# A graph network's edge stage: blocks cut into three sub-blocks, a moving one-hot of 1050 columns, resident one-hots of src mod 125, fp32 edge sums

## The chip, the cores and the metric

The kernel runs on one NeuronCore of a Trainium2 chip. A core has engines that each work through their own list of instructions: TensorE (PE, matrix products into PSUM), VectorE (DVE), ScalarE (ACT), GpSimd (POOL) and SyncE (SP, which here only issues DMAs). They wait for one another through semaphores. The metric is the device time of one execution in microseconds; the median of several runs counts.

## What is computed

Four graph layers work on 3125 nodes with 256 features and 50,000 edges that are sorted by their target, `dst`. The edges are the same in all four, and only the third uses edge features (64 per edge). The stage in question prepares what the layers need of the edges:

```
agg_count[s, d] = number of edges with src = s and dst = d     # 3125 x 3125
deg[d]          = number of edges with dst = d
e_sum[d]        = sum over edges into d of relu(ea @ ee_w1 + ee_b1)   # 256 wide
```

In the reference these are hidden in `segment_sum(h[src] * norm, dst)` (the sum over edges is a product with the count matrix), in the attention layers' segment maxima (which need to know where the count is zero) and in

```
e   = relu(ea @ ee_w1 + ee_b1) @ ee_w2 + ee_b2
agg = segment_sum(x[src] + e, dst)
```

where the second product is done after the sum.

## The kernel before

The program runs stage by stage, with a barrier between any two: `stage_windows`, `stage_edges`, then the layers. The change touches the first two, and two loads of the sums later on.

The 3125 nodes are 25 blocks of 125. The 50,000 edges are 400 tiles of 125, taken as 200 pairs. As `dst` is sorted, a block of targets meets a contiguous run of pairs, its window. `stage_windows` (L66) finds the 25 windows: the smallest and largest `dst` of each pair, compared with each block's limits. They go to DRAM and back to one partition, from where each engine loads its loop bounds into registers (`next_window`, L210).

`stage_edges` (L164) loops over the blocks and inside over the pairs of the block's window; every engine has its own copy of the loop. For a pair and for each of its two tiles:

- SP loads the pair's edge features, `ea` (L256). There are two slots; a load waits for the load before it and for the last reader of its slot.
- ACT splits the features into a high and a low f16 part (`f_hilo`, `f_low`, L376, L377), DVE subtracts for the low part (L316), PE does the first edge product (four matmuls, L425 and L427), ACT takes the Relu (`r_hi`, L385) and DVE the remainder (`r_lo`, L338).
- DVE makes two one-hot matrices with `is_equal`: `dst_hot` (125 edges x 125 targets of the block, L334) and `src_hot` (125 edges x all 3125 sources, padded to 3200, L335).
- PE multiplies them, 25 matmuls per tile (L445): `src_hot`'s 128 columns of one source block are the stationary operand, `dst_hot` the moving one. The 25 results of 128 x 125 lie side by side in seven banks of PSUM and are summed there over the block's pairs.
- PE adds the edges' values into `esum` with four matmuls (L451, L453): `sum_hot`, a copy of `dst_hot`, times `r_hi` and `r_lo`. A column of ones beside `r_hi` gives the degree.

At a block's end ACT and DVE copy the 25 results to `a_out` (L394, L351, L353), DVE copies the degree and the sum (L354, L355), and PE zeroes the banks with seven matmuls (L438), the first of them waiting for the copies. POOL stores `a_out`, `e_out` and, later, `m_out` (L275, L276, L281). `m_out`, the mask of empty entries, is made by DVE from `a_out` one block late (`masks`, L319).

The order of an engine's work is the order in which it is written; there is no scheduler. The loop of a pass is, on PE:

```
for i in range(2):
    pe.wait_ge(s_hot, t * 2 + (i + 1))
    for c in range(NB):
        mm = pe.matmul(chunk(c), src_hot[:, i, c, :], dst_hot[:, i, :], ...)
pe.wait_ge(s_rlo, t + 1)
pe.wait_ge(s_sumhot, t + 2)
```

The input `x` of the layers (`xs`, 3 MB) is loaded by SP at the head of the stage (L245), ahead of the first `ea`.

Of the kernel before, what the change touches and what calls it, by code (L numbers as in the profile page):

```python
# [21 lines left out]
P = 125  # L22
# [9 lines left out]
CENTER = 1562  # L32
# [33 lines left out]
def stage_windows(nc, k, dst):  # L66
# [5 lines left out]
    with ExitStack() as ctx:  # L72
# [6 lines left out]
        ones = sb("ones_w", [H, NB], F32)  # L79
        blk_lo = sb("blk_lo", [NB, 1], F32)  # L80
        blk_hi = sb("blk_hi", [NB, 1], F32)
        pair_id = sb("pair_id", [NB, 2, H], F32)
        meets = sb("meets", [NB, 2, H], F32)
        cand = sb("cand", [NB, 2, 2, H], F32)
        lohi = sb("lohi", [NB, 2], F32)
        lohi_i = sb("lohi_i", [NB, 2], I32)
        s_in, s_tab, s_diag, s_row, s_win, s_out = (sem(x) for x in (
            "w_in", "w_tables", "w_diag", "w_rows", "w_windows", "w_out"))
        rows = k.ps[0:NB, 0, 0:4 * H].rearrange("p (s h) -> p s h", s=4)
        with nc.Block() as block:  # L90
            @block.sync
            def _(sp):
                sp.dma_start(pairs_i[:], dst.rearrange("(p a e) -> p a e", a=2, e=2 * P)).then_inc(s_in, 16)
                sp.wait_ge(s_win, 1)
                sp.dma_start(k.windows_dram, lohi_i[:]).then_inc(s_out, 16)
                sp.wait_ge(s_out, 16)
                sp.dma_start(k.windows[:, 0:2 * NB], k.windows_dram.rearrange("b s -> (b s)")[None, :]).then_inc(s_out, 16)
                sp.wait_ge(s_out, 32)

            @block.gpsimd  # L100
            def _(pool):

                pool.memset(k.src_iota[:], 9999.0)
                pool.drain()
                pool.iota(k.src_iota[:, :, 0:P], pattern=[[P, NB], [1, P]], base=-CENTER, channel_multiplier=0,
                          allow_small_or_imprecise_dtypes=True)
                pool.iota(k.dst_iota[:], pattern=[[1, P]], base=0, channel_multiplier=0,
                          allow_small_or_imprecise_dtypes=True)
                pool.iota(blk_lo[:], pattern=[[0, 1]], base=0, channel_multiplier=P,
                          allow_small_or_imprecise_dtypes=True)  # L110
                pool.iota(blk_hi[:], pattern=[[0, 1]], base=P, channel_multiplier=P,
                          allow_small_or_imprecise_dtypes=True)
                pool.iota(pair_id[:], pattern=[[1, 2], [2, H]], base=1, channel_multiplier=0,
                          allow_small_or_imprecise_dtypes=True)
# [7 lines left out]
            def _(dve):  # L122
                dve.memset(ones[:], 1.0)
                dve.memset(k.windows[:, 2 * NB:], 0)
# [10 lines left out]
                dve.drain().then_inc(s_diag, 1)  # L135
                dve.wait_ge(s_row, 1)
                dve.tensor_scalar(meets[:], rows[:, 2:4, :], blk_lo[:, 0:1], None, ALU.is_ge)
                dve.drain()
                dve.scalar_tensor_tensor(meets[:], rows[:, 0:2, :], blk_hi[:, 0:1], meets[:], ALU.is_lt, ALU.mult)
# [13 lines left out]
                dve.drain().then_inc(s_win, 1)  # L153

# [9 lines left out]
def stage_edges(nc, k, srcT, dstT, eaT, ee_w1, ee_b1, x):  # L164
# [7 lines left out]
    B_HI, B_LO = EDIM, 96  # L172
    with ExitStack() as ctx:
        sb, sem = sb_of(nc, ctx), sem_of(nc, ctx)
        ids_i = sb("ids_i", [P, 2, 2 * NPAIR], I32)
        src_f = sb("src_f", [P, 2 * NPAIR], F32)
        dst_f = sb("dst_f", [P, 2 * NPAIR], F32)
        dst_blk = sb("dst_blk", [P, P], F16)
        src_hot = sb("src_hot", [P, 2, NB, PAD], F16)
        dst_hot = sb("dst_hot", [P, 2, P], F16)  # L180
        sum_hot = sb("sum_hot", [P, 2, P], F16)
# [6 lines left out]
        r_hi = sb("r_hi", [P, 2, D + 1], F16)  # L188
        r_lo = sb("r_lo", [P, 2, D], F16)
        zero = sb("zero_e", [P, 512], F16)  # L190
        a_out = sb("a_out", [128, N], F16)
        m_out = sb("m_out", [128, N], BF16)
        e_out = sb("e_out", [P, D], F32)
        s_ids, s_w, s_set, s_store, s_mstore = (sem(x) for x in ("e_ids", "e_w", "e_set", "e_store", "e_mstore"))

        s_ea, s_fhi, s_flo, s_mlp, s_rhi, s_rlo, s_hot, s_acc, s_out_a, s_out_v, s_free, s_masks, s_mfree = (sem(x) for x in (
            "e_ea", "e_fhi", "e_flo", "e_mlp", "e_rhi", "e_rlo", "e_hot", "e_acc", "e_out_a", "e_out_v", "e_free", "e_masks",
            "e_mfree"))
        s_used = [sem("e_used0"), sem("e_used1")]
        s_sumhot = sem("e_sumhot")  # L200

        s_seen, s_ready = sem("e_seen"), sem("e_ready")
        s_x = sem("e_x")
        mlp = k.ps[0:P, 7, :].rearrange("p (i f) -> p i f", i=2)
        esum = k.ps[0:P, 6, 128:128 + D + 1]

        def chunk(c):
            return k.ps[:, c // 4, (c % 4) * P:(c % 4 + 1) * P]

        def next_window(eng, regs, b):  # L210

            for n, reg in enumerate(regs):
                eng.reg_load(reg, k.windows[0:1, 2 * b + n:2 * b + n + 1] if isinstance(b, int)
                             else k.windows[0:1, bass.ds(b * 2 + n, 1)])
# [6 lines left out]
        def window(eng, regs, b):  # L221
# [3 lines left out]
            next_window(eng, regs, b + 1)  # L225
# [7 lines left out]

        with nc.Block() as block:
            @block.sync
            def _(sp):
                sp.dma_start(ids_i[:, 0], srcT).then_inc(s_ids, 16)
                sp.dma_start(ids_i[:, 1], dstT).then_inc(s_ids, 16)
# [5 lines left out]

                sp.dma_start(k.xs[:], x.rearrange("(b p) d -> p b d", p=P)).then_inc(s_x, 16)  # L245
# [3 lines left out]
                with sp.Fori(0, NB) as b:  # L249
                    lo, hi = window(sp, regs, b)  # L250
                    with sp.Fori(lo, hi) as j:
                        t = sp.snap(done)
                        sp.wait_ge(s_flo, t + 1)
                        sp.wait_ge(s_fhi, t * 2 + 2)
# [4 lines left out]

                t = sp.snap(done)  # L260
                sp.wait_ge(s_flo, t + 1)
                sp.wait_ge(s_fhi, t * 2 + 2)
                sp.wait_ge(s_ea, t * 16 + 16)
                sp.dma_start(ea[:, bass.ds(t % 2, 1)].rearrange("p a e -> p (a e)"), eaT[:, 0:2 * P]).then_inc(s_ea, 16)
                sp.wait_ge(s_ea, t * 16 + 32)
                sp.sem_inc(s_seen, 1)
                sp.wait_ge(s_x, 16)

            @block.gpsimd
            def _(pool):  # L270
                with pool.Fori(0, NB) as b:
# [14 lines left out]
            def _(dve):  # L286
# [40 lines left out]
                def body(b, first=False):  # L327
# [18 lines left out]
                    if not first:  # L346
                        masks(b - 1)
# [1447 lines left out]
```

## Time and profile before

| | |
|---|---|
| median of 3 runs | 3477.25 us (3476.47 to 3478.52) |
| the profiled execution, its own time | 3476.9 us |
| its span in the profile | 3475.2 us |
| PE, DVE, ACT, POOL busy | 3016.4, 2525.6, 1374.4, 72.3 us |
| mean granted clock of PE | 0.957 of full speed |

The span goes from the first instruction to the last; the execution's own time is a little longer. Busy times are sums over stages of different kinds, so they do not say what bounds a stage. A matmul's duration is its latency; matmuls overlap, and what one costs is the distance between two starts. An fp32 matmul shows as two records. Times of single instructions below are in us from the start of the span.

### The profile page before, as it was taken

To read this page: it belongs to the slowest core of one execution; us is meant where nothing else is said; L and a number is where in the kernel's file an instruction comes from. 1 tells how busy PE (TensorE), PEld (TensorE's weight loads), DVE (VectorE), ACT (ScalarE), POOL (GpSimd) and SP (SyncE) were. 2 spreads that over 40 slices of the span, in tenths; PEclk is the share of its full clock that TensorE was granted. 3 is DMA by queue.
4 is the path that set the end of the run, shared out by engine and by line. 5 is a ranking of instruction groups with operands and counts; after the bars stand their busy time and mean duration, and the time that the engine had idled before them with its cause. 6 is when DMAs were issued, how large, how long until landed. Compare 5 with 4: busy or idle time off the path is not lost. (4 is left out here: it accounts for less than half of the span.)

```text
span 3475.2 us, 70545 instructions
## 1 busy us (share of the span) xinstructions
PE 3016.4 (87%) x23266; PEld 2387.2 (69%) x23267; DVE 2525.6 (73%) x4932; ACT 1374.4 (40%) x2721; POOL 72.3 (2%) x91
## 2 busy tenths in 40 slices
PE   3999999999959999977889697999995899878885
PEld 3999998888836565645767465676663677656664
DVE  4999999999922222248998444777776899679995
ACT  1333333333310000015556212666664566545553
POOL 0000000000000000000000000100000000000000
PEclk9999999999979999988999898999997899989997
DMA  1112222232333333324331452100001542144311
GB/s 60 35 45 72 72 72 91 91 103 97 106 135 120 108 119 114 120 72 157 121 101 37 135 166 79 19 0 0 0 0 55 184 123 90 48 144 128 112 55 37
DMA packets 188113, 297.63 MB, mean 86 GB/s; under 512 B 27024, under 2 KB 166535, under 8 KB 188040
## 3 DMA queue, kind: packets, MB, share of 16 engines
q1 hardware_dynamic: 179640, 253.53, 23.7%
q0 software_dynamic: 8400, 43.21, 3.3%
q8 instruction: 36, 0.59, 0.1%
q14 instruction: 37, 0.30, 0.0%
HBM read 248.73 MB, written 47.96 MB: 85 GB/s over the span
## 5 line engine op out<-in xcount | busy, mean ns | idle before, releaser
L1267 PE MATMUL ps<-h_att,t_p 125*125 125x257 f32 x3750 | 858.3, 387 | 101.0 <-DVE t_p L1224 82.0
L1267 PEld LDWEIGHTS ps<-h_att,t_p 125*125 125x125 f32 x3750 | 687.6, 189 | 263.9 <-DVE t_p L1224 144.3
L445 PE MATMUL ps<-dst_hot,src_hot 125*128 125x125 f16 x11150 | 653.4, 218 | 1.0
L445 PEld LDWEIGHTS ps<-dst_hot,src_hot 125*128 125x128 f16 x11150 | 633.5, 97 | 15.6 <-DVE src_hot L335 12.5
L335 DVE TENSOR_SCALAR src_hot<-src_iota,src_f 125x3200 f16<-125x3200 f16 x446 | 466.8, 1047 | 0.0
L1121 ACT ACTIVATE t_e<-t_rrow,q 125x625 f32<-125x625 f32 x375 | 306.0, 816 | 345.7 <-DVE t_x L1212 338.6
L385 ACT ACTIVATE r_hi<-ps 125x512 f16<-125x512 f32 x223 | 134.7, 604 | 532.2 <-PE ps L427 532.2
L1224 DVE SCALAR_TENSOR_TENSOR t_p<-t_x,t_counts 125x625 f32<-125x625 f32 x375 | 302.1, 806 | 37.9 <-PE ps L1267 26.2
L1212 DVE TENSOR_TENSOR t_x<-t_e 125x625 f32<-125x625 f32 x375 | 301.2, 803 | 37.3 <-ACT t_e L1123 33.3
L660 PE MATMUL ps<-parts_a,a_ring 125*125 125x512 f16 x1250 | 282.6, 383 | 47.9 <-DMA g_bias<-in_L_gnn_b 47.9
L1123 ACT ACTIVATE t_e<-t_rrow,q_slope 125x625 f32<-125x625 f32 x375 | 300.6, 802 | 0.0
L727 DVE TENSOR_TENSOR g_z<-ps,g_z_lo 125x256 f32<-125x256 f32 x75 | 31.8, 424 | 334.3 <-ACT g_z_lo L695 334.3
L660 PEld LDWEIGHTS ps<-parts_a,a_ring 125*125 125x125 f16 x1250 | 172.3, 138 | 147.5 <-DMA g_bias<-in_L_gnn_b 48.6
L1150 DVE SCALAR_TENSOR_TENSOR m_qmax<-m_masks,q,m_qmax 125x625 f32<-125x625 bf16 x288 | 249.5, 866 | 2.7
L695 ACT ACTIVATE g_z_lo<-ps 125x256 f32<-125x256 f32 x75 | 28.7, 383 | 479.2 <-PE ps L662 479.2
L660 PE MATMUL ps<-parts_c,a_ring 125*125 125x512 f16 x625 | 140.9, 383 | 33.5 <-DMA gi_eps<-in_L_gnn_eps 33.5
L1415 PE MATMUL ps<-mw_hi,m_ut_hi 128*125 128x512 f16 x400 | 154.5, 386 | 12.2 <-ACT m_ut_hi L1495 12.0
L338 DVE SCALAR_TENSOR_TENSOR r_lo<-ps,r_hi 125x512 f16<-125x512 f32 x223 | 153.8, 690 | 0.2 <-ACT r_hi L385 0.2
L1495 ACT ACTIVATE m_ut<-ps,mw_cols 128x125 f32<-128x125 f32 x400 | 145.6, 499 | 21.1 <-PE ps L1406 21.1
L1415 PE MATMUL ps<-mw_lo,m_ut_hi 128*125 128x512 f16 x400 | 153.1, 383 | 0.0
L425 PE MATMUL ps<-w_hi_e,f_hilo 128*125 128x256 f16 x448 | 111.9, 274 | 44.6 <-DVE f_hilo L316 44.6
L660 PE MATMUL ps<-parts_b,a_ring 125*125 125x512 f16 x625 | 141.2, 383 | 6.0 <-DMA g_bias<-in_L_gnn_b 6.0
(237 smaller groups left out, 4042.6 us busy)
## 6 DMA issues: line engine op xcount, KB each, us to landing
a_ring<-a_dram SPq DMA_DIRECT2D x100, 781.2 KB, 4.4
m_masks<-m_dram SPq DMA_DIRECT2D x75, 781.2 KB, 6.2
t_counts<-a_dram SPq DMA_DIRECT2D x75, 781.2 KB, 4.6
ea<-in_eaT SPq DMA_DIRECT2D x224, 125.0 KB, 2.1
a_dram<-a_out POOLq DMA_DIRECT2D x25, 781.2 KB, 4.0
m_dram<-m_out POOLq DMA_DIRECT2D x25, 781.2 KB, 3.7
gi_staged<-in_L_gnn_w SPq DMA_DIRECT2D x10, 512.0 KB, 6.2
xs<-in_x SPq DMA_DIRECT2D x1, 3125.0 KB
```

The lines of the kernel that those rows point to most:

```text
L335: dve.tensor_scalar(src_hot[:, i], k.src_iota[0:P], src_f[:, bass.ds(j * 2 + i, 1)], None, ALU.is_equal).then_inc(s_hot, 1)
L338: dve.scalar_tensor_tensor(r_lo[:], mlp[:], 0.0, r_hi[:, :, 0:D], ALU.max, ALU.subtract).then_inc(s_rlo, 1)
L445: mm = pe.matmul(chunk(c), src_hot[:, i, c, :], dst_hot[:, i, :], start=False, stop=False, skip_group_check=True)
L660: pe.matmul(k.ps[0:P, bank, :], a_ring[0:P, i, c * P:(c + 1) * P], parts[:, c, :], start=(c == 0), stop=False)
L1121: act.activation(e[:, m, 0, :], rrow[:, 0].rearrange("p j n -> p (j n)"), ACT.Exp, bias=k.q[:, c:c + 1])
L1123: act.activation(e[:, m, 1, :], rrow[:, 1].rearrange("p j n -> p (j n)"), ACT.Exp, bias=k.q_slope[:, c:c + 1]).then_inc(s_e, 1)
L1150: dve.scalar_tensor_tensor(qmax[:], chunk(masks, c), k.q[:, c:c + 1], qmax[:], ALU.add, ALU.max).then_inc(s_max, 1)
L1212: dve.tensor_tensor(x[:, c % 2].rearrange("p j n -> p (j n)"), e[:, m, 0, :], e[:, m, 1, :], ALU.max).then_inc(s_x, 1)
L1224: dve.scalar_tensor_tensor(p[:, p_slot(c)], x[:, c % 2], 1.0, chunk(counts, c), ALU.min, ALU.mult).then_inc(s_p, 1)
L1267: mm = pe.matmul(k.ps[0:P, j, 0:D + 1], p[:, p_slot(c), j, :], k.h[:, c, :], start=(c == 0), stop=(c == NB - 1))
L1415: pe.matmul(ps_m[1][:, n, :], ut_hi[:, 0, c, :], part_w[:, c, n * 512:(n + 1) * 512], start=(c == 0 and part_w is w2_hi), stop=False, skip ...
L1495: act.activation(ut_hi[:, 0, c, :] if high else ut[:, l, c, :], ps_u[:, c // 4, c % 4, :], ACT.Relu, bias=cols[:, 2 * l + 1, c:c + 1], sca ...
```

## The change

`stage_windows` gets 75 windows in place of 25: each block is cut into sub-blocks of 42, 42 and 41 targets (`W, SUBS = 42, 3`). It also loads the ids, and it computes three tables that stay in memory: `low_hot`, for each of the 400 tiles the one-hot of `src mod 125` (125 edges x 128); `key`, which is `2600 * (src div 125) + dst` per edge, in two versions with `dst` clipped from above or below; and `t_iota`, unsigned 16-bit, `2600 * c + w` for the 25 source blocks c and 42 targets w. In `stage_edges` the comparison of `t_iota + begin` with an edge's `key` (`begin` is the sub-block's first target) gives `marks`, 125 edges x 1050: a single one where source block and target fit. PE multiplies `low_hot` (stationary) with `marks` (moving), 504, 504 and 42 columns, into three banks. The banks 0 to 2 and 3 to 5 take turns from sub-block to sub-block, bank 6 is the edge product's. The edge sums are fp32: a 42-wide fp32 `dst_hot` times an fp32 `r`. `a_out` and `e_out` have two sides for alternate blocks. The degree is stored with the sums in `e_dram` (257 wide), and SP reads that column back at the stage's end. `xs` is loaded by POOL's queue. The loop over sub-blocks is written out three deep and then in two loops of six sub-blocks, one for each version of `key`.

```diff
-def stage_windows(nc, k, dst):
+def stage_windows(nc, k, dst, srcT, dstT):
...
+                sp.dma_start(ids_i[:, 0], srcT).then_inc(s_ids, 16)
+                sp.dma_start(ids_i[:, 1], dstT).then_inc(s_ids, 16)
...
-                pool.memset(k.src_iota[:], 9999.0)
-                pool.drain()
-                pool.iota(k.src_iota[:, :, 0:P], pattern=[[P, NB], [1, P]], base=-CENTER, channel_multiplier=0,
...
+                def low_ones(first, end):
+
+                    for n in range(first, end):
+                        part = slice(n * LOT, (n + 1) * LOT)
+                        dve.tensor_tensor(k.low_hot[:, part, :], lo_iota[:].unsqueeze(1).to_broadcast([P, LOT, PAD]),
+                                          low[:, part].unsqueeze(2).to_broadcast([P, LOT, PAD]), ALU.is_equal)
...
                 dve.drain().then_inc(s_win, 1)
+                low_ones(0, 2 * NPAIR // LOT)
...
-                sp.dma_start(k.xs[:], x.rearrange("(b p) d -> p b d", p=P)).then_inc(s_x, 16)
...
+                pool.dma_start(k.xs[:], x.rearrange("(b p) d -> p b d", p=P)).then_inc(s_x, 16)
...
+                sp.wait_ge(s_stored, 1)
+                with nc.allow_non_contiguous_dma(reason="one column"):
+                    sp.dma_start(k.deg[:], k.e_dram[:, :, D].rearrange("b p -> p b")).then_inc(s_deg, 16)
...
+                        def marks_of(i):
+                            dve.wait_ge(s_used[i], t + 1)
+                            dve.tensor_scalar(marks[:, i], k.t_iota[:].rearrange("p c w -> p (c w)"), begin, key[:, tile[i]],
+                                              ALU.add, ALU.is_equal).then_inc(s_marks, 1)
+
+                        marks_of(0)
+                        dve.wait_ge(s_fhi, t + 1)
+                        dve.scalar_tensor_tensor(f_hilo[EDIM:128], slot_of(ea[EDIM:128], t), SCALE, f_hilo[EDIM:128], ALU.mult,
+                                                 ALU.subtract).then_inc(s_flo, 1)
+                        marks_of(1)
+                        dve.wait_ge(s_acc, t + 1)
...
+                            hot = dve.tensor_scalar(dst_hot[:, i, :], k.dst_iota[:], begin, k.dst_f[:, tile[i]], ALU.add,
+                                                    ALU.is_equal)
...
+                    with act.Fori(lo, hi) as j:
...
+                        act.wait_ge(s_mlp, t + 1)
+                        act.wait_ge(s_ea, t * 16 + 32)
...
+                        act.wait_ge(s_acc, t + 1)
+                        act.wait_ge(s_mlp, t + 2)
+                        act.activation(r[:, :, 0:D], mlp[:], ACT.Relu).then_inc(s_r, 1)
...
+                    act.wait_ge(s_acc, t + 1)
+                    act.copy(a_out[:, side, 0:2 * HALF, part * W:part * W + wide].rearrange("p (k c) n -> p k c n", k=2),
...
+                    pe.wait_ge(s_out_a, s + 1)
+                    pe.wait_ge(s_out_v, s + 1)
+                    for m, wide in enumerate((HALF * W, HALF * W, 64 + D + 1)):
+                        pe.matmul(k.ps[:, 3 * h + m, 0:wide], zero[:, 0:128], zero[:, 0:wide], start=True, stop=True,
...
+                            pe.wait_ge(s_marks, t * 2 + (i + 1))
+                            hot = k.low_hot[:, bass.ds(j * 2 + i, 1), :].rearrange("p a n -> p (a n)")
+                            for m, (c, end) in enumerate(((0, HALF), (HALF, 2 * HALF), (2 * HALF, NB))):
+                                mm = pe.matmul(k.ps[:, 3 * h + m, 0:(end - c) * W], hot, marks[:, i, c * W:end * W], start=False,
...
+                        pe.wait_ge(s_hot, t + 1)
+                        pe.wait_ge(s_r, t + 1)
+                        for i in range(2):
+                            mm = pe.matmul(esum(h), dst_hot[:, i, :], r[:, i, :], start=False, stop=False,
```

Three places show how the lists of instructions move. First PE, one pass of the pair loop in `stage_edges`, before (`src_hot` and `dst_hot` are the one-hots, `f_hilo`, `f_low` the edge features; an ISA or REGISTER_ALU row is a wait or a register's arithmetic):

```order
L440 UNCONDITIONAL_BRANCH
L441 ISA
L445 MATMUL ps<-dst_hot,src_hot 128x125 x25
L443 REGISTER_ALU
L445 MATMUL ps<-dst_hot,src_hot 128x125 x25
L448 REGISTER_ALU
L449 REGISTER_ALU
L451 MATMUL ps<-r_hi,sum_hot 125x257
```

and the same pass now, from the third of its four feature products (`f_hilo`, `f_low`) on:

```order
L474 MATMUL ps<-w_hi_e,f_hilo 125x256
L475 MATMUL ps<-w_low_e,f_low 125x256
L479 ISA
L482 ISA
L482 MATMUL ps<-marks,low_hot 128x504 x2
L482 MATMUL ps<-marks,low_hot 128x42
L479 REGISTER_ALU
L482 ISA
L482 MATMUL ps<-marks,low_hot 128x504 x2
L482 MATMUL ps<-marks,low_hot 128x42
L485 REGISTER_ALU
L488 MATMUL ps<-r_e,dst_hot 42x257 x2
```

The fifty products of 125 columns are six of up to 504, the four edge sums are two, and the edge product of a pass now stands at its own pass's head, where before it stood at the end of the pass in front.

Second ACT, from a pass to the end of a block, before:

```order
L376 ACTIVATE f_hilo<-ea 128x250
L377 ACTIVATE f_low<-ea 64x250
L381 REGISTER_ALU
L381 COMPARE_AND_BRANCH
L391 ISA
L394 CAST a_out<-ps 128x1000 x2
```

and now, from a pass to the end of a sub-block and into the next:

```order
L429 ACTIVATE r_e<-ps 125x2x256
L430 ISA
L420 COMPARE_AND_BRANCH
L435 ISA
L437 CAST a_out<-ps 128x24x42
L265 ISA
L255 TENSOR_LOAD windows x2
L420 UNCONDITIONAL_BRANCH
L421 ISA
L423 ISA
L425 ISA
L425 ACTIVATE f_hilo<-ea 128x250
```

Before, the features of the next pass were copied in front of the block's end; now the copy of the results and two register loads stand between a sub-block's last Relu and the next features.

Third DVE, where `stage_windows` ends and `stage_edges` begins (`lohi` are the windows), before:

```order
L150 SCALAR_TENSOR_TENSOR lohi<-lohi 25x1
L152 CAST lohi_i<-lohi 25x2
L90 UNCONDITIONAL_BRANCH
L285 UNCONDITIONAL_BRANCH
L287 MEMSET w_in_e 64x256
```

and now:

```order
L195 SCALAR_TENSOR_TENSOR lohi<-lohi 75x1
L197 CAST lohi_i<-lohi 75x2
L143 TENSOR_TENSOR low_hot<-lo_iota,src_low 125x1280 x40
L100 UNCONDITIONAL_BRANCH
L340 UNCONDITIONAL_BRANCH
```

The forty instructions that fill `low_hot` stand between the windows and the edge stage's first instruction.

## Rows read from the trace of the kernel before

**Rows 1.** Busy time by stretch: us; busy of PE, PEld, DVE, ACT, POOL; clock; DMA.

```profile
57.00:954.00 897.00, 866.08 (x13107) 823.97 (x13108) 861.53 (x1706) 308.80 (x717) 50.67 (x71) 1.00 0.24 77
```

**Rows 2.** Order of time, one pass: start, duration (us), engine, line, operation.

```profile
299.85 2.93 PE L445 MATMUL ps<-dst_hot,src_hot 125*128 125x125 f16 x50
...
302.62 0.27 PE L451 MATMUL ps<-r_hi,sum_hot 125*125 125x257 f16 x1
...
303.40 0.27 PE L427 MATMUL ps<-w_low_e,f_low 97*125 97x256 f16 x1
...
303.51 2.93 PE L445 MATMUL ps<-dst_hot,src_hot 125*128 125x125 f16 x50
303.70 0.60 ACT L385 ACTIVATE r_hi<-ps 125x512 f16<-125x512 f32 x1 [2.46 <-PE ps L427]
```

**Rows 3.** Groups by line: count | busy us, mean ns of one | idle before, releaser.

```profile
L335 DVE TENSOR_SCALAR src_hot<-src_iota,src_f 125x3200 f16<-125x3200 f16 x446 | 466.8, 1047 | 0.0
...
L334 DVE TENSOR_SCALAR dst_hot<-dst_blk,dst_f 125x125 f16<-125x125 f16 x446 | 114.4, 257 | 15.9 <-issue 1.2 <-PE ps L445 1.2
...
L316 DVE SCALAR_TENSOR_TENSOR f_hilo<-ea,f_hilo 64x250 f16<-64x250 f16 x224 | 93.5, 417 | 34.1 <-ACT f_low L377 27.2
```

**Rows 4.** Order of time at the end of a block.

```profile
376.18 0.27 PE L427 MATMUL ps<-w_low_e,f_low 97*125 97x256 f16 x1
...
376.38 1.89 ACT L394 CAST a_out<-ps 128x1000 f16<-128x1000 f32 x2 [2.35 <-DVEq L325]
...
379.60 2.94 PE L445 MATMUL ps<-dst_hot,src_hot 125*128 125x125 f16 x50
```

**Rows 5.** Two runs of matmuls in order of time, and one group by line.

```profile
1004.60 5.56 PE L660 MATMUL ps<-parts_a,a_ring 125*125 125x512 f16 x25
...
3019.78 6.88 PE L1267 MATMUL ps<-h_att,t_p 125*125 125x257 f32 x31
...
L1267 PE MATMUL ps<-h_att,t_p 125*125 125x257 f32 x3750 | 858.3, 387 | 101.0 <-DVE t_p L1224 82.0
```

**Rows 6.** Groups by line: a mask of 16-bit data, an int32 cast.

```profile
L324 DVE TENSOR_SCALAR m_out<-a_out 128x3125 bf16<-128x3125 f16 x25 | 24.5, 979 | 9.1 <-issue 6.4 <-POOLq L283 2.7
...
L126 DVE CAST pairs<-pairs_i 100x500 f32<-100x500 int32 x1 | 0.4, 422 | 2.6 <-DMA pairs_i<-in_dst 2.6
```

**Rows 7.** DMA issues (KB, us to landing); the queue in 24:56 and 2172:2216.

```profile
ea<-in_eaT SPq DMA_DIRECT2D x224, 125.0 KB, 2.1
...
m_dram<-m_out POOLq DMA_DIRECT2D x25, 781.2 KB, 3.7
...
q1 hardware_dynamic: 3453, 3.49, 33.4%
...
q1 hardware_dynamic: 6807, 1.64, 26.0%
```

**Rows 8.** Order of time from the windows to the first features.

```profile
14.12 0.16 DVE L152 CAST lohi_i<-lohi 25x2 int32<-25x2 f32 x1
...
19.29 0.27 DVE L287 MEMSET w_in_e<- 64x256 f32 x1 [5.01 <-PEq L90]
...
27.81 0.29 DVE L307 TENSOR_SCALAR w_low_e<-w_in_e 1x256 f16<-1x256 f32 x1
...
54.40 0.41 ACT L376 ACTIVATE f_hilo<-ea 128x250 f16 x1 [33.95 <-DMA ea<-in_eaT]
```

**Rows 9.** Order of time: two broadcast products of 1280 columns.

```profile
977.62 2.89 DVE L527 TENSOR_TENSOR first_g<-xs,dinv_lo 125x1280 f32<-125x1280 f32 x2
```

**Rows 10.** Order of time at the end of the stage.

```profile
964.87 0.54 POOL L281 DMA_DIRECT2D m_dram<-m_out  x1 [3.79 <-DMA e_dram<-e_out]
...
975.39 2.65 SPq L556 DMA_DIRECT2D a_ring<-a_dram  x5
```

**Rows 11.** Busy time by stretch, as rows 1, in two later stages.

```profile
1675.00:1680.00 5.00, 3.34 (x16) 2.45 (x15) 4.42 (x8) 2.04 (x3) 0.00 (x0) 1.00 0.01 2
1580.00:1590.00 10.00, 3.57 (x17) 2.60 (x16) 7.66 (x19) 2.67 (x5) 0.00 (x0) 0.76 0.05 2
```

More of the change, by code:

```diff
@@ L232, in dram, with sub_blocks @@
             return t[b] if isinstance(b, int) else t[bass.ds(b, 1)].rearrange("a p n -> (a p) n")
+        def sub_blocks(eng, body):
+            for s in range(SUBS):
+                body(s, s % 2, s, 0, 0, "low")
+            for half, first, end in (("low", 0, FIRST_HIGH // 2), ("high", FIRST_HIGH // 2, NB // 2)):
+                with eng.Fori(first, end) as it:
+                    for n in range(2 * SUBS):
+                        body(it * (2 * SUBS) + (SUBS + n), (SUBS + n) % 2, n % SUBS, it * 2 + (1 + n // SUBS),
+                             (1 + n // SUBS) % 2, half)
         with nc.Block() as block:
@@ L327, in body, with masks @@
-                def body(b, first=False):
-                    lo, hi = window(dve, regs, b)
+                def masks(b, side):
+                    dve.wait_ge(s_out_a, b * SUBS + (SUBS + 2))
+                    dve.wait_ge(s_out_v, b * SUBS + (SUBS + 2))
+                    dve.wait_ge(s_mfree, b + 1)
+                    dve.tensor_scalar(m_out[:], a_out[:, side].rearrange("p c n -> p (c n)"), 0.0, -BIG, ALU.is_equal,
+                                      ALU.mult).then_inc(s_masks, 1)
@@ L353, in body @@
-                    dve.tensor_copy(a_out[:, 24 * P:], chunk(24))
-                    dve.tensor_copy(col(k.deg, b), esum[:, D:D + 1])
-                    dve.tensor_scalar(e_out[:], esum[:, 0:D], 1.0 / SCALE, None, ALU.mult).then_inc(s_out_v, 1)
-                low_features(dve.snap(done))
-                body(0, first=True)
-                with dve.Fori(1, NB) as b:
-                    body(b)
-                masks(NB - 1)
+                        tile = [bass.ds(j * 2 + i, 1) for i in range(2)]
@@ new lines, in body @@
+                        marks_of(1)
+                        dve.wait_ge(s_acc, t + 1)
+                        for i in range(2):
+                            hot = dve.tensor_scalar(dst_hot[:, i, :], k.dst_iota[:], begin, k.dst_f[:, tile[i]], ALU.add,
+                                                    ALU.is_equal)
+                        hot.then_inc(s_hot, 1)
+                        dve.reg_add(done, done, 1)
+                    if part == 1 and not isinstance(b, int):
+                        masks(b - 1, 1 - side)
@@ L363, in _ @@
+                    if part == 0:
+                        dve.wait_ge(s_free, b + 1)
+                    t = dve.snap(done)
+                    dve.wait_ge(s_acc, t + 1)
+                    dve.tensor_copy(a_out[:, side, 2 * HALF, part * W:part * W + wide], k.ps[:, 3 * h + 2, 0:wide])
+                    dve.tensor_scalar(e_out[:, side, part], esum(h), 1.0 / SCALE, None, ALU.mult).then_inc(s_out_v, 1)
+                sub_blocks(dve, body)
+                masks(NB - 1, 0)
             @block.scalar
@@ L369, in _, with body @@
                 act.reg_mov(done, 0)
-                def high_features(t):
-                    act.wait_ge(s_mlp, t * 2 + 2)
-                    act.wait_ge(s_ea, t * 16 + 32)
-                    act.sem_inc(s_ready, 1)
-                    act.activation(f_hilo[:], slot_of(ea, t), ACT.Copy, scale=SCALE).then_inc(s_fhi, 1)
-                    act.activation(f_low[0:EDIM], slot_of(ea[0:EDIM], t), ACT.Copy, scale=SCALE / LO).then_inc(s_fhi, 1)
-                def body(b, first=False):
-                    lo, hi = window(act, regs, b)
+                def body(s, h, part, b, side, half):
+                    lo, hi = window(act, regs, s)
+                    wide = min(W, P - part * W)
@@ L390, in body @@
[L390 removed]
+                    if part == 0:
+                        act.wait_ge(s_free, b + 1)
+                        if not isinstance(b, int):
+                            act.wait_ge(s_masks, b)
                     t = act.snap(done)
[L392 to L395 removed]
```

305 lines of the change are left out of this document (142 added, 163 removed).

## Prediction, before the change was run

> **What bounds the kernel now.** I read the busy time by stretch first. In the edge stage (57 to 954 us) PE is busy 866 of 897 us and DVE 861, at full clock [rows 1], so both look full; which of them sets the pace is read from the order of time. There the reader is to see one pass of the pair loop (two tiles of 125 edges): the 50 small matmuls of L445 begin at 299.85, the edge sums (L451, L453) at 302.62, the last of the edge MLP's four matmuls (L425, L427) at 303.40, and the next 50 at 303.51, each starting where the one before hands PE on [rows 2]. PE never waits, so a pass costs 3.66 us of PE: 2.77 for the 50, and 0.89 for eight matmuls of 256 columns, 0.11 each: 0.44 for the edge sums, 0.44 for the MLP. DVE is nearly as long, because each pass builds two 3200-wide one-hots at 1.05 us [rows 3]; its count, 446, is two per pass, so there were 223 passes. Third, the end of a block: the MLP's last matmul begins at 376.18 and would hand PE on 0.11 later, but the next block's first small matmul begins at 379.60, after the copies out of PSUM and the zeroing [rows 4]. So a boundary costs 3.3 us. Check: 223 x 3.66 + 25 x 3.3 = 899 us, which is the stage's loop, about a quarter of the run.
>
> **The change, part by part.** The sum is made against the profiled execution, 3476.9 us by its own clock (span 3475.2), 0.35 below the median of the three runs, 3477.25; the difference is nothing here.
>
> *Number of passes.* A sub-block of 42 or 41 target nodes visits every pair of tiles that touches it. Counting on the reference's sorted dst gives 223 visits for 25 blocks (as the trace has) and 273 for 75 sub-blocks.
>
> *One pass on PE.* The 50 matmuls of 125 columns become two of 504 and one of 42 columns per tile. A stretch of 25 f16 matmuls of 512 columns lasts 5.56 us; less the 0.39 that a lone one is long, over 24, that is 0.216 us from start to start [rows 5], so 504 cost 0.2125; for 42 columns I take the 0.055 of a 125-column one (2.77 / 50), nothing being its lower end. That is 0.48 a tile, 0.96 a pass. The edge sum in fp32 runs as two records per matmul: 31 records of 257 columns in 6.88 us are, in the same way, 0.217 each [rows 5], two matmuls 0.87 instead of 0.44. The MLP stays at 0.44. Sum 2.27 us instead of 3.66.
>
> *The other engines in a pass.* DVE: a mark of 1050 columns from 16-bit to 16-bit with two per-partition scalars. m_out, 16-bit to 16-bit with two operations, does 3125 in 0.98 us, 0.31 ns an element [rows 6]; 1050 are 0.33, and with the whole of a 125-wide one-hot (0.26 [rows 3]) for the fixed part 0.59, which I take. Two marks, the low features (0.42) and two 42-wide one-hots (at most 0.26 each) are 2.1 at most: hidden under PE. r_lo is gone. ACT: two copies and one Relu, as before. SP: each ea load waits for the one before, and one lands in 2.1 us [rows 7]; with SP's own work this is as long as PE's pass. The prefetch is two passes deep, so I take 2.30 a pass, with 2.27 as the low end and 2.5 as the high end (a load 0.2 longer beside the stores). 273 x 2.30 = 628 us against 816.
>
> *The boundary.* PSUM now has two places, so PE's zeroing (1329 columns, 0.56 us) runs while the old place is copied. But ACT does the copy itself, and only then the next features (the rows of ACT's order, above). From the moment at which the last edge sum hands PE on, the chain is: 0.17 until its result is there (0.39 less 0.22 [rows 5]); ACT's copy of 1008 columns, 0.95 (two of 1000 take 1.89 [rows 4]); ACT's register loads and the set-up of its next loop, as far as they outlast the copy, which no row prices (0.3; from nothing to 0.6); the feature copy, 0.41 [rows 8]; DVE's subtraction, 0.42 [rows 3]; and four hops between engines of some 0.03 (the MLP's end at 303.67 to ACT at 303.70 [rows 2]). That is 2.35 us until the MLP can start. 74 x 2.35 = 174 us against 83. The work on the masks (0.98 on DVE, still once a block) sits in the second sub-block beside the edge sum, at no cost while ACT's chain is the longer. So the loop goes from 899 to 802: **-97 us**.
>
> *The set-up.* DVE must now build all 400 resident one-hots before the stage starts: 40 tensor_tensor of 1280 elements. The same form, 1280 wide with a broadcast operand, takes 1.42 us start to start [rows 9]; 40 are 57 us. They start when the window numbers are out, 14.3 us before [rows 8], about 15 now; the window DMAs run beside them. So the stage starts at about 73 or 74 in place of 19. Against this stands a wait that goes: the first feature copy ran at 54.40 because its ea load was queued behind xs, ACT having idled 34 us [rows 8]. xs now goes on POOL's queue, ahead of stores of which the first comes 43 passes, some 100 us, later. From the stage's start to the finished weights it was 8.8 us (19.29 to 28.1 [rows 8]), some of it for the ids, which are loaded earlier now; with register loads the first copy comes some 8 us into the stage, at 82: **+28 us**. xs keeps a third of the DMA engines busy from 24 to 56 [rows 7] and now shares them with the first ea loads: **+4**, an estimate, between nothing and 2 us for each of some ten loads.
>
> The Trainium skill, in VectorE: DVE Perf Modes, The perf-mode tier table, gives 16-bit tensor_tensor twice the fp32 rate; the row above is fp32, and by that rule the tables would cost about 30 us; no row here shows such an instruction. The Vector Engine (DVE) Microarchitecture Reference, 5.1, reports one rate only where one 2-byte element is read again and again as the second source, which is what the table's scalar side does. I stay with the row.
>
> *The end.* The degree no longer comes from a DVE copy: after POOL's last store SP gathers 3125 single words. Those go to 125 partitions, and xs, of the same shape, kept 33.4% of 16 engines busy, that is 5 [rows 7]. Short packets in a stretch of 250-byte ones took 0.26 x 16 x 44 us / 6807 = 27 ns [rows 7]; 3125 x 27 / 5 = 17 us, and 2 to land. Before, the last mask store was issued at 964.87 and the next stage began at 975.39, 10.5 later [rows 10]. Now it is 3.7 for that store [rows 7] plus 19 and a little: **+12 us**. Low end: all 16 engines, 5 us, so nothing; high end: xs's own 0.334 x 16 x 32 us / 3453 = 50 ns a packet, 31 us, so +26.
>
> Sum: -97 + 28 + 4 + 12 = -53 us, **3424 us**.
>
> **The rivals.**
>
> *Boundaries eat it (slower).* Three times as many loop ends, each with branches, register loads and a copy on the engine that also starts the next pass. If each costs what one of the 25 cost, 3.3 us, the loss is 74 x 0.95 = 70 and the time 3494; it turns to slower from about 3.1 us a boundary. For it: the shortest sub-blocks have two passes, so there is no long run to hide anything. Against it: the 3.3 us hold 1.9 of ACT copies and a wait for masks that are no longer in the chain. 7 in 100.
>
> *The marks run one element at a time.* No row has an unsigned 16-bit input. At the 1.1 ns an element of the row for one-at-a-time work [rows 9] a mark costs 1.2, with a fixed part up to 1.4, DVE some 3.4 us a pass, and the loop 273 x 1.1 = 300 us more, 3724. It decides once a mark is over some 0.7. Against it: an int32 cast of 500 took 0.42 us [rows 6], 0.84 ns an element with its fixed part, so integers do not bar the faster rates. 3 in 100.
>
> *The clock falls.* PE now idles 1.8 us at each boundary. At 1.2 GHz a pass is 4.5 us; if only the first pass after each boundary ran so, 74 x 2.27 = 168 us, 3592. The trace holds 1.00 over 5 us with PE busy 3.3 of them, and falls to 0.76 where it was busy 3.6 of 10 [rows 11]; here PE would be busy 5.1 of 6.9 even in two-pass sub-blocks. The Trainium skill, TensorE: Matmul & The Clock Gate, A second HAM failure mode, reports such falling and rising for a kernel that cycles through PSUM banks with short idles; by that rule this rival would be the result, and the row at 1675 speaks against it. 4 in 100.
>
> *The tables run faster.* At the 0.84 ns an element of the int32 row, less its fixed part (0.26 at most), 1280 elements take about 0.8 us: 40 x 0.6 = 25 us less, 3399. The operands are 16-bit, where the row I took is fp32; the broadcast on both sides speaks against. 15 in 100.
>
> *The loads set the pace.* If stores and xs stretch each ea load and its issue to 3.12 us, the pauses at the boundaries only fill up: 273 x 3.12 = 852 us in place of 802, 3474, no change. One load at a time against a pass that is 1.4 us shorter speaks for it, the pause at each boundary, in which loads catch up, against. 5 in 100.
>
> **How the numbers follow.** The forecast has 66 in 100. About 0.2%, 7 us, is what a measurement of this kernel can tell from no change. Faster: forecast and tables, 0.81. Same: the loads, 0.05. Slower: boundaries, marks and clock, 0.14. The range goes from 3370 (faster tables, 25, ACT's register loads hidden, 22, and half of the gather's low end) to 3480 (slow loads, or the gather's high end, 14, and 0.5 us more per boundary, 37); marks, clock and the full boundary rival lie outside.
>
> **What would show it.** A pass of 2.3 us between MLP starts, PE without idle within a sub-block; marks under 0.6 us; PE idle 1.8 us at each sub-block's start, ended by DVE's f_hilo; 40 table instructions of 1.4 us before the first copy near 82 us; 23 us from the last mask store's issue to the next stage; everything later unchanged. Wrong, if the pass is over 2.6 or the boundary over 3 us.

## The result: slower, and the profile after

The changed kernel takes **3524.39 us** (median of 4 runs, 3523.65 to 3528.2) against 3477.88 of the kernel before beside it (4 runs): a ratio of 1.0136, 95% interval 1.0121 to 1.0151. It is slower by 47 us (1.4%) where 53 us less were forecast, and lies outside the range. The profiled execution took 3524.68 us, its span is 3522.7. The next stage begins at 1024.12 us where it began at 975.39 before, 48.7 later; after that the two run alike (2498.6 and 2499.8 us), so the whole loss lies in this stage and its set-up.

By stretch of the kernel after (columns as in [rows 1]):

```profile
60.00:110.00 50.00, 18.31 (x59) 7.67 (x59) 24.59 (x42) 6.59 (x14) 3.98 (x1) 0.86 0.27 80
110.00:300.00 190.00, 175.20 (x979) 90.14 (x980) 138.77 (x359) 97.17 (x214) 4.13 (x7) 1.00 0.22 61
500.00:700.00 200.00, 163.46 (x858) 80.53 (x858) 127.59 (x331) 94.48 (x191) 15.08 (x25) 0.97 0.29 92
```

Before, PE and DVE were full [rows 1]; now DVE is busy 0.64 of the time and PE 0.82 between 500 and 700, where the sub-blocks are short. Groups of the kernel after, up to 1024 us:

```profile
L488 PE MATMUL ps<-r_e,dst_hot 125*42 125x257 f32 x1092 | 304.8, 403 | 0.0
L482 PE MATMUL ps<-marks,low_hot 125*128 125x504 f16 (+1 forms) x1638 | 304.0, 321 | 0.0
L383 DVE TENSOR_SCALAR marks<-t_iota,begin,key 125x1050 f16<-125x1050 uint16 x546 | 303.4, 556 | 169.5 <-PE ps L482 94.7 <-issue 65.8
L143 DVE TENSOR_TENSOR low_hot<-lo_iota,src_low 125x1280 f16<-125x1280 f16 x40 | 56.2, 1481 | 0.1
```

The marks (L383) take 0.556 us, against 1.05 for the one-hots they replace [rows 3], and the moving matmuls of a pass are short. But a second group of the same weight stands beside them now: the fp32 edge sums (L488; two matmuls a pass, which show as four records, 1092 in 273 passes).

One pass of the kernel after, in order of time (engine and line, out<-in):

```profile
313.30 0.32 PE L474 MATMUL ps<-w_hi_e,f_hilo 128*125 128x256 f16 x1
...
313.79 1.06 PE L482 MATMUL ps<-marks,low_hot 125*128 125x504 f16 x6
313.99 0.60 ACT L429 ACTIVATE r_e<-ps 125x512 f32<-125x512 f32 x1 [1.30 <-PE ps L475]
...
314.59 0.41 ACT L425 ACTIVATE f_hilo<-ea 128x250 f16 x1
314.79 1.06 PE L488 MATMUL ps<-r_e,dst_hot 125*42 125x257 f32 x4
...
315.21 0.42 DVE L388 SCALAR_TENSOR_TENSOR f_hilo<-ea,f_hilo 64x250 f16<-64x250 f16 x1
...
315.85 0.32 PE L474 MATMUL ps<-w_hi_e,f_hilo 128*125 128x256 f16 x1
```

PE's own work, from start to start, is 0.49 for the MLP, 1.00 for the marks' matmuls and 0.99 for the edge sums: 2.48 us, which is the median of all passes. The pass shown takes 2.55, because a second chain is as long: the Relu starts 0.69 after the MLP's start, the features of the next pass at 1.29, their low halves at 1.91 and the next MLP at 2.55, all through one f_hilo.

The end of a sub-block, and the first pass after it:

```profile
303.12 1.06 PE L488 MATMUL ps<-r_e,dst_hot 125*42 125x257 f32 x4
...
304.22 1.02 ACT L437 CAST a_out<-ps 128x1008 f16<-128x1008 f32 x1 [1.30 <-PE ps L488]
...
304.34 0.41 DVE L404 TENSOR_SCALAR e_out<-ps 42x257 f32<-42x257 f32 x1
304.40 0.72 PE L467 MATMUL ps<-zero_e 125*128 125x504 f16 x3 [0.21 <-issue]
305.46 0.41 ACT L425 ACTIVATE f_hilo<-ea 128x250 f16 x1 [0.22 <-issue]
305.50 0.56 DVE L383 TENSOR_SCALAR marks<-t_iota,begin,key 125x1050 f16<-125x1050 uint16 x1 [0.75 <-issue]
...
306.09 0.42 DVE L388 SCALAR_TENSOR_TENSOR f_hilo<-ea,f_hilo 64x250 f16<-64x250 f16 x1
...
306.65 0.29 PE L474 MATMUL ps<-w_hi_e,f_hilo 128*125 128x256 f16 x1 [1.53 <-DVE f_hilo L388]
...
307.12 1.74 PE L482 MATMUL ps<-marks,low_hot 125*128 125x504 f16 x6
```

The last edge sum hands PE on at 304.11 (0.99 after its start) and the next MLP starts at 306.65: 2.54 us. 61 of the 74 boundaries are like this; twelve of the others, at each of which the loop of six sub-blocks turns, take 3.1 to 3.5, and the mean of all is 2.66. Two engines arrive together here: ACT by its copy and the features, DVE by its two copies and the first mark, which ends at 306.06, only 0.03 before the low features start. Here the pass that follows is slow as well (1.74 instead of 1.06 for the marks' matmuls; 4.00 us in all), and the granted clock of those stretches says why:

```profile
304.00:306.00 2.00, 0.91 (x4) 0.22 (x3) 1.02 (x3) 1.55 (x3) 0.56 (x1) 1.00 0.45 188
306.00:308.00 2.00, 1.35 (x8) 0.92 (x9) 1.45 (x5) 0.86 (x3) 0.00 (x0) 0.83 0.61 219
308.00:310.00 2.00, 2.00 (x6) 0.75 (x5) 1.53 (x3) 0.63 (x2) 0.00 (x0) 0.50 0.24 66
```

After PE's pause the clock is at 0.50, the lower of its two levels (1.2 GHz), for most of a pass. 14 of the 75 first passes are like this (3.8 to 4.1 us); which of the 75 it hits, no run shows.

The first passes wait for their loads, with xs on its way (ACT in order of time; then the loads' KB and median us to landing):

```profile
83.08 0.41 ACT L425 ACTIVATE f_hilo<-ea 128x250 f16 x1 [10.16 <-DMA ea<-in_eaT]
...
90.28 0.41 ACT L425 ACTIVATE f_hilo<-ea 128x250 f16 x1 [4.27 <-DMA ea<-in_eaT]
...
96.85 0.41 ACT L425 ACTIVATE f_hilo<-ea 128x250 f16 x1 [4.12 <-DMA ea<-in_eaT]
...
103.45 0.41 ACT L425 ACTIVATE f_hilo<-ea 128x250 f16 x1 [4.15 <-DMA ea<-in_eaT]
```

```profile
ea<-in_eaT SPq DMA_DIRECT2D x273, 125.0 KB, 2.1
xs<-in_x POOLq DMA_DIRECT2D x1, 3125.0 KB, 37.5
```

Four passes take 6.5 to 7.2 us; the five loads issued while xs was on its way landed after 6.3 to 7.0 us. And the end, the degree's gather (L310):

```profile
1011.52 0.56 POOL L329 DMA_DIRECT2D m_dram<-m_out  x1 [3.73 <-DMA e_dram<-e_out]
```

```profile
1015.43 0.35 SPq L310 DMA_DIRECT2D deg<-e_dram  x1
1024.12 2.90 SPq L593 DMA_DIRECT2D a_ring<-a_dram  x5
```

It takes 8.7 us until the next stage begins, and that is 12.6 after the last mask store's issue (10.5 before [rows 10]).

### The profile page after: what moved, and what is told of

It is laid out like the page before. It is cut to its first block and busy times, and to the rows that moved or that the text cites. A ratio compares the mean times of both kernels' runs of the same rounds, so it can differ in the third digit from the quotient of the medians.

```text
span 3522.7 us, 54888 instructions
## 1 busy us (share of the span) xinstructions
PE 2921.6 (83%) x14200; PEld 1946.1 (55%) x14201; DVE 2318.0 (66%) x4812; ACT 1497.2 (43%) x2894; POOL 79.0 (2%) x118
## 5 line engine op out<-in xcount | busy, mean ns | idle before, releaser
L383 DVE TENSOR_SCALAR marks<-t_iota,begin,key 125x1050 f16<-125x1050 uint16 x546 | 303.4, 556 | 169.5 <-PE ps L482 94.7
L429 ACT ACTIVATE r_e<-ps 125x512 f32<-125x512 f32 x273 | 163.4, 598 | 345.5 <-PE ps L475 345.5
L488 PE MATMUL ps<-r_e,dst_hot 125*42 125x257 f32 x1092 | 304.8, 403 | 0.0
L482 PE MATMUL ps<-marks,low_hot 125*128 125x504 f16 (+1 forms) x1638 | 304.0, 321 | 0.0
L474 PE MATMUL ps<-w_hi_e,f_hilo 128*125 128x256 f16 x546 | 148.7, 296 | 131.0 <-DVE f_hilo L388 130.5
L474 PEld LDWEIGHTS ps<-w_hi_e,f_hilo 128*125 128x125 f16 x546 | 74.9, 137 | 247.3 <-ACT f_low L426 196.3
L482 PEld LDWEIGHTS ps<-marks,low_hot 125*128 x1638 | 143.3, 99 | 106.3 <-issue 12.2
L488 PEld LDWEIGHTS ps<-r_e,dst_hot 125*42 125x42 f32 x1092 | 111.1, 122 | 124.5 <-issue 74.4
```

The source lines that it names most:

```text
L383: dve.tensor_scalar(marks[:, i], k.t_iota[:].rearrange("p c w -> p (c w)"), begin, key[:, tile[i]], ALU.add, ALU.is_equal).then_inc(s_mark ...
L429: act.activation(r[:, :, 0:D], mlp[:], ACT.Relu).then_inc(s_r, 1)
L474: pe.matmul(mlp[:, i], f_hilo[:, i, :], w_hi[:], start=True, stop=False, skip_group_check=True)
L482: mm = pe.matmul(k.ps[:, 3 * h + m, 0:(end - c) * W], hot, marks[:, i, c * W:end * W], start=False, stop=False, skip_group_check=True)
L488: mm = pe.matmul(esum(h), dst_hot[:, i, :], r[:, i, :], start=False, stop=False, skip_group_check=True)
```

## The experiments

Each kernel is the changed one with the edit shown; "before" is the kernel before on the same chip. From chip to chip the kernel before took 3477.88 to 3480.32 us, so a difference of 2 or 3 us between a run and the changed kernel says nothing. "Loop" is the time from the first MLP to the end of the last edge sum, 919.8 us in the changed kernel.

**1. Features one pass ahead.** Two places for f_hilo and f_low; ACT's order in a pass:

```diff
+ features(t + 1)
  Relu(t)
- (features(t) stood ahead of Relu(t))
```

> Edge features in two places instead of one: ACT makes the features of pass t+1 (and DVE their low halves) in pass t, ahead of the Relu of pass t, so that they lie ready when a sub-block ends. Theory A (the chain over the single feature buffer: MLP, Relu, feature copy, low halves, next MLP, 2.45 us, and at a boundary the PSUM copy ahead of the next features): the boundary's 2.54 us (esum handing PE on to next MLP) goes, and what then starts last are DVE's marks (306.17 in the trace of the changed kernel, against 307.12 when PE wanted them after the MLP): 0.95 us x 74 = 70 us, some 7 more in the passes of 2.55, and 0 to 21 if the half-clock passes go with the pause; 3425 to 3447 us. Rival B (loads of the edge features or PE's own order set the boundary): under 20 us, 3505 or more. Rival C (nothing queued in front matters, the clock does): the pauses shrink but passes at half clock stay at 13.

Measured 3491.91 us, ratio to before 1.0034 [1.0022, 1.0047]. The MLP now follows the zeroing at once, but PE stops one step further on:

```profile
702.48 0.72 PE L489 MATMUL ps<-zero_e 125*128 125x504 f16 x3 [0.21 <-issue]
703.04 0.27 PE L496 MATMUL ps<-w_hi_e,f_hilo 128*125 128x256 f16 x1
...
704.33 0.62 PE L504 MATMUL ps<-marks,low_hot 125*128 125x504 f16 x3 [0.68 <-DVE marks L399]
705.43 0.62 PE L504 MATMUL ps<-marks,low_hot 125*128 125x504 f16 x3 [0.49 <-DVE marks L399]
```

The boundaries, each with the pass before it, gave back 123 us, and the first passes took 93 of them (nearly all 3.9 to 4.2 us, at full clock). So there are two chains at a boundary: ACT's through its copy, and DVE's through its two small copies, the register loads and the marks. That is 45 us above theory A's range, whose account of ACT's chain holds and which priced the second too low: it took the wait for the first mark, not that the low features of the next pass then stand between the two marks. In this run those low features are the edit's own doing, so the 93 us are not the price of DVE's copies alone. The other passes stay at a median of 2.48 us with the features ready early: 2.48 is PE's own work.

**2. xs moved into the stage.** POOL issues its load after the first block's stores.

> The load of xs is issued by POOL after the first block's stores instead of ahead of the stage. Theory: the first eight passes lose 17 us (36.7 us for eight in place of 8 x 2.46) because xs and the edge features share the DMA engines; moved to where the passes wait for nothing else, it costs a few us at most: 3505 to 3512 us, and ACT no longer idles 4 us a pass for ea at 83 to 110 us. Rival: wherever xs runs it slows the same number of loads, so the 17 us only move: 3520 to 3528. Rival 2: block stores queue up behind it on POOL and a sub-block waits for its free place: over 3524.

Measured 3523.7 us, 1.0126 [1.0109, 1.0142]. The first eight passes fell from 36.7 to 22 us, and at the new place, where POOL issues xs at 240.88, five passes take 5.5 to 6.7:

```profile
254.97 0.41 ACT L425 ACTIVATE f_hilo<-ea 128x250 f16 x1 [2.99 <-DMA ea<-in_eaT]
...
261.62 0.41 ACT L425 ACTIVATE f_hilo<-ea 128x250 f16 x1 [3.75 <-DMA ea<-in_eaT]
```

The first rival: the cost travels with the load. The first MLP starts at 80.6 us instead of 84.3, so xs had also held up the load of the first pass.

**3. Zeroing three times.**

```diff
- for m, wide in enumerate((HALF * W, HALF * W, 64 + D + 1)):
+ for m, wide in tuple(enumerate((HALF * W, HALF * W, 64 + D + 1))) * 3:
```

> Each sub-block's place in PSUM is zeroed three times in a row instead of once (same values): PE is busy 1.7 us instead of 0.56 in the 2.54 us boundary, and the next MLP is not delayed as long as the zeroing ends first (0.2 + 1.68 us after the last edge sum). Theory clock: the 13 first passes of a sub-block that ran at a granted clock of 0.5 (4.0 us instead of 2.46, some 21 us in all) do so because PE paused; with the pause filled they go: about 3503 us, first passes all near 2.5. Rival 1: PE's idle share has nothing to do with it: still 10 to 15 such passes, 3524. Rival 2: three zeroings end too late at those boundaries where PE waits for the outer loop's turn (0.8 us): up to 13 x 0.5 = 6 us more.

Measured 3506.01 us, 1.0073 [1.0056, 1.0089], 18 less than the changed kernel for more work. The boundaries are as long as they were (380.4 us with the pass before each, both times), but no first pass runs at the lower clock any more. PE across a boundary:

```profile
309.31 1.84 PE L467 MATMUL ps<-zero_e 125*128 125x504 f16 x9 [0.23 <-issue]
311.54 0.29 PE L474 MATMUL ps<-w_hi_e,f_hilo 128*125 128x256 f16 x1 [0.39 <-DVE f_hilo L388]
```

So it is PE's pause that costs the clock. The Trainium skill, TensorE: Matmul & The Clock Gate, A second HAM failure mode, tells of such falls where a kernel cycles through PSUM banks with short idles; the trace of the changed kernel, whose PE idles some 1.5 us in a boundary after the zeroing, agrees for 14 of 75 first passes.

**4. Edge sums in f16.** r and dst_hot in f16.

> Edge sums in f16 instead of fp32 (the low half of the MLP's output is left out): two matmuls of about 0.11 us instead of four records of 0.25, so PE's own work in a pass falls from 2.48 to 1.71 us. Theory A (the chain over the single feature buffer is as long as PE's work, 2.45 to 2.55 us): the pass stays at 2.45 to 2.55 and only the last edge sum of each sub-block ends 0.77 earlier: 74 x 0.77 = 57 us, 3465 us, with PE idle some 0.7 us in each pass, ended by DVE's low features. Rival (PE alone sets the pass): 273 x 0.77 = 210 us, 3314 us. A lower clock from PE's idling would take some of either back.

Measured 3476.09 us, 0.9989 [0.9979, 0.9998]. A pass keeps a median of 2.45 us though PE has 0.77 less to do, and PE now waits in it for the low features:

```profile
735.31 0.40 PE L488 MATMUL ps<-r_e,dst_hot 125*42 125x257 f16 x2
...
735.74 0.42 DVE L388 SCALAR_TENSOR_TENSOR f_hilo<-ea,f_hilo 64x250 f16<-64x250 f16 x1
...
736.30 0.29 PE L474 MATMUL ps<-w_hi_e,f_hilo 128*125 128x256 f16 x1 [0.59 <-DVE f_hilo L388]
```

The gain is that of the boundaries, 4.34 us in place of 5.03 with the pass before. Theory A, with a median 11 us above what it gave. PE pauses more here, and 29 first passes ran at a granted clock below 0.9, where 15 did in the changed kernel. With run 1, a pass has two bounds, PE's 2.48 and the chain's 2.45 to 2.55.

**5. Both boundary chains opened.** ACT: Relu(t), then features(t+1), one place. DVE copies a sub-block's last columns and edge sums at the end of the next one:

```diff
- copies(done, h, part, side)
+ copies(before, 1 - h, part - 1, side)
```

> Two moves together. ACT: Relu of pass t, then the features of pass t+1, so that at the end of a sub-block they are made before the PSUM copy. DVE: its two small copies out of PSUM come one sub-block later, so that DVE never waits for the last edge sum and goes on to the next marks. Theory (a boundary is held by two chains, one through ACT's copy and one through DVE's copies; the run with features ahead freed only the first and the pause came back as waits for marks): now PE pauses only for its own zeroing, 0.2 to 0.3 us until it starts and 0.56: 74 x 0.85 = 63 us in place of 198; passes stay at 2.48 to 2.55; some 20 us for the masks that now lie ahead of every third sub-block's marks; no half-clock passes. Loop 273 x 2.49 + 63 + 20 + 17 (first eight passes) = 780 in place of 920: 3385 us, range 3370 to 3410. Rival (something else holds the boundary, as loads of the features or loop ends on PE): 3460 or more.

Measured **3385.99 us**, 0.9730 [0.9714, 0.9747]; loop 780.7. PE across a boundary now:

```profile
701.08 1.06 PE L506 MATMUL ps<-r_e,dst_hot 125*42 125x257 f32 x4
702.38 0.72 PE L485 MATMUL ps<-zero_e 125*128 125x504 f16 x3 [0.23 <-issue]
702.93 0.27 PE L492 MATMUL ps<-w_hi_e,f_hilo 128*125 128x256 f16 x1
...
703.38 1.06 PE L500 MATMUL ps<-marks,low_hot 125*128 125x504 f16 x6
```

From 702.07 to 702.93, 0.86 us, and no first pass at the lower clock.

**6. xs in the set-up**, while DVE builds the tables.

> The load of xs is issued in the set-up, where DVE builds the tables for 56 us and hardly a DMA runs, and POOL waits for it there. Theory (xs slows every feature load that it meets, wherever it is: 5 passes of 5.5 to 6.7 us where it was moved into the stage): with no feature load to meet, the first eight passes fall from 36.7 to 22 us and the first MLP starts 4 us earlier: 3503 to 3506 us. Rival (the ids and windows that the set-up loads are slowed instead, or the first passes are slow by themselves): the tables start later, 3515 to 3530.

Measured 3508.85 us (3504.95 to 3523.28), 1.0098 [1.0076, 1.0121]; the first eight passes take 22 us. The theory holds, with the median 3 us above what it gave. The tables begin 2.2 us later than in the changed kernel (17.42, 15.21) and the first MLP comes 1.3 us earlier (83.0) and not 4, so a little of the rival too.

**7. The tables made in the stage**, five pairs ahead, one DVE instruction a pass.

> The resident one-hots of src mod 125 are not built before the stage but in it: the first five pairs of tiles ahead, then in each pass those of the pair five further on, one DVE instruction of 256 elements (1.16 ns an element by the 1.48 us of 1280, some 0.35 us). Set-up 39 x 1.40 = 55 us shorter. Theory 1 (DVE has 0.4 us to spare in a pass of 2.48, idle until PE frees the marks): hidden, 3469 to 3480 us. Theory 2 (the low features of the next pass queue up behind it and the chain MLP, Relu, features, low features, MLP is as long as the pass): each pass 0.1 to 0.35 longer, 27 to 95 us, 3496 to 3565. At a boundary the instruction runs while DVE waits for the last edge sum, at no cost.

Measured 3474.68 us, 0.9985 [0.9975, 0.9994]. The first MLP comes at 35.0 instead of 84.3, and the passes keep their 2.48:

```profile
L400 DVE TENSOR_TENSOR low_hot<-lo_iota,src_low 125x256 f16 x273 | 114.1, 418 | 0.0
```

114 us of DVE, 0.42 a pass, are hidden. Theory 1.

**8 to 11. Pieces of xs, and the parts together.** Run 8: the changed kernel with xs in 25 loads of one block, behind each block's stores. Run 9: run 5 with these. Run 10: run 9 with the tables of run 7. Run 11: run 10 with DVE's lagged copies on ACT.

> Only the load of xs is changed: 25 loads of 125 KB, one after each block's stores, in place of one of 3125 KB ahead of the stage. Theory (a feature load that meets a short piece is late by 1 to 2 us, and two places of features hide that): the 17 us of the first eight passes and the 4 us ahead of the first MLP go and nothing comes back: 3503 to 3508 us. Rival (the same 17 us in 25 pieces, as where the whole load was moved): 3518 to 3526.

> The run with Relu ahead of the next features and DVE's lagged copies (3386 us), with xs in 25 pieces. Theory: the two gains add, 3386 - 21 = 3365 us. Rival: passes now follow each other without the pauses in which late feature loads could catch up, so the pieces cost some 0.5 us each: 3378 or more.

> As the run before in this list, and the one-hots of src mod 125 made in the stage, five pairs ahead. In the run with these alone the first MLP came at 60.8 us, with the first feature load held back by xs, not at the 29 us that the shorter set-up allows; with xs in pieces nothing holds it. Theory 1 (DVE sets the pace once it no longer pauses at the boundaries: a sub-block of 3.64 passes costs DVE 3.64 x 2.45 + 0.6 of copies + 0.64 of registers + a third of 0.98 = 10.5 us, PE 9.9): 3365 - 55 + 74 x 0.6 = 3354 us. Theory 2 (DVE still has room): 3310 us.

> As the run before in this list, but the two small copies out of PSUM (lagging by a sub-block) are ACT's, in the 0.7 us for which it waits for the last edge sum. Theory 1 (DVE set the pace): DVE falls to 9.9 us a sub-block, PE's own 9.9 is the bound again: 3310 to 3320 us. Theory 2 (DVE had room): no gain, the same as the run before within 5 us, or some us more where ACT's copies delay the big one.

Run 8: 3517.77 us, 1.0106 [1.0089, 1.0123]. The stage ends 11 us earlier, half of what was expected: nine passes take 3 to 3.6 us, where the changed kernel has five. And 5.7 us more stand behind the stage, which no run explains; the profiled executions of runs 3 and 10 have 4.6 and 4.9 more there. Run 9: 3376.30, 0.9699 [0.9682, 0.9715]: 10 less than run 5 and not 21, with 12 passes of 3.3 to 3.7 us. In both the rival is right by half: the pieces cost 0.3 to 0.4 us each. Run 10: 3322.29, 0.9544 [0.9528, 0.9560], between the two theories by their numbers. Both numbers stood on the 3365 us expected of run 9; from its 3376 theory 2 (DVE has room) gives 3321, which is what came, and the loop is no longer than in run 9 (769 and 771 us). (Run 7's first MLP, which that expectation puts at 60.8 us, is at 35.0; 60.8 is its fifth pass.) Run 11: **3314.29**, 0.9524 [0.9509, 0.9540], inside theory 1's range, but not by its account: the 8 us that moving the copies to ACT brought are a fifth of the 44 that DVE's load had been priced at. In run 11 PE is busy 95 to 100% of the time, at full clock (columns as above):

```profile
30.00:100.00 70.00, 69.90 (x384) 36.07 (x382) 62.52 (x164) 33.23 (x82) 0.00 (x0) 1.00 0.19 50
500.00:700.00 200.00, 189.38 (x1054) 97.56 (x1053) 166.63 (x425) 120.49 (x291) 26.19 (x44) 1.00 0.40 124
```

## Why the prediction was wrong, step by step

The direction failed by a sum: 100 us between 3424 and 3524.7, made of terms that were nearly all priced too low. The largest is PE's pass; the boundary and the clock, which the sum had at nothing, come next.

- **Set-up, +28: right.** First feature copy at 83.08 (82 forecast); the 40 table instructions are 1.48 us long and take 56.2 together (57 forecast). The rival of faster tables falls; the Trainium skill's page Vector Engine (DVE) Microarchitecture Reference, 5.1, reports only the single (1x) rate where one 16-bit element is read again and again as a source, and the 1.48 us, as long as the fp32 row's, agree with it.
- **Marks: right.** 0.556 us (0.59 taken), where the rival for the unsigned 16-bit input had 1.2 to 1.4.
- **Loads and marks as rivals: neither came.** Outside the stretch with xs, ACT waited for a late load nine times, 0.2 to 1.1 us each and 4 in all, the other passes stay at 2.48, and DVE is busy 0.64 of the time.
- **"One pass on PE", 2.30: 49 us short.** It is 2.48 (273 x 0.18). The edge sums are 0.99, not 0.87: their four records are 0.25, 0.22 and 0.22 us apart and the next MLP comes 0.31 after the last, in run 1 too, where its features lay ready. The price, four records of 0.217 [rows 5], came from an unbroken run of like matmuls and had nothing for the change from one group to the next. The MLP is 0.49, not 0.44, the marks' matmuls 1.00, not 0.96. Why a change costs this, no run shows. The working added PE's durations and never closed the loop over the one f_hilo; run 4 shows that this chain alone would have held the pass at 2.45.
- **"The boundary", 2.35: 23 us short.** The mechanism was right, ACT's copy ahead of the next features. Usually it is 2.54: 1.35 until the features start, where 1.42 was taken, and 1.19 from there to the MLP, where 0.95 was taken with four hops of 0.03 (the terms add up to 2.37, not 2.35). The hops are the miss: the low features start 0.22 after the copy's end, the MLP 0.14 after theirs. The turn of the outer loop, at twelve boundaries, had no price; with these the mean is 2.66. What the working missed as well is that DVE's chain was as long (runs 1 and 5).
- **"The clock falls", a rival with 4 in 100: true in part, 22 us.** Not every first pass but 14 of 75 ran at half clock, some 1.55 us more each. The row taken against it (full clock with PE busy 3.34 of 5 us [rows 11]) did not exclude this. Run 3 shows it. The step that failed is that the sum had this term at nothing.
- **"xs keeps a third of the DMA engines busy", +4: it is 17.** Four passes of 6.5 to 7.2 us. The loads were taken as up to 2 us late; they were 4 us late, one at a time (runs 2 and 6). In runs 2 and 8 the first MLP starts 3.6 us earlier, so xs's share is nearer 21, and of the set-up's 28 it is some 4.
- **"The end", +12: it is +2.** The gather took 8.7 us; the forecast had 19.

Working out the rest: 49 + 23 + 22 + 13 (xs) - 10 (end) + 1 (first copy) = 98, and 7 us are single passes of 2.6 to 3.6 us; 4 us less come from the stage's last stores and the work behind it: 101 in all, the 100 us of the miss. So the "boundaries eat it" rival was right about the side and half right about the place: boundaries and the clock behind them are 45 of the 98. The condition set for being wrong, a pass over 2.6 or a boundary over 3 us, was itself wrong: the usual pass and the usual boundary stayed below, and the sum still turned, because a saving of 97 us in the loop was the difference of two terms of 800 to 900 us and every one of 273 passes and 74 boundaries could move it.

## What to carry to other kernels

When work that filled an engine is cut, write down the loop through each single buffer (here MLP, Relu, features, low halves, MLP) as well as each engine's sum; the longer one is the pass. More loop ends mean that every engine's own loop-end work lies in a chain: moving one out (run 1) only shows the next, and the gain comes when all that wait for the last result are moved off it (33 us in run 1, 138 in run 5; both also end the half-clock passes, 22 us). No run moved DVE's copies alone, so what each chain holds by itself is not shown. Where a forecast is a small difference of large sums, an error of 0.2 us per pass decides its sign, and the range must say so.

## What the runs showed of the hardware

Zeroing PSUM two more times made the kernel 18 us faster, by keeping PE's clock up: 14 passes at half clock became none. A 3125 KB load beside 125 KB loads made each of these that it met late by some 4 us, at both places in the stage where it was issued, and cut into 25 pieces behind the stores it still cost about half.
